# Token-to-partition mapping by thirds in a fused patch-embedding, attention and feed-forward kernel

## Chip, cores and metric

The kernel runs on one core of one Trainium2 chip. The metric is the device time of one execution in microseconds (us); lower is better. Three executions of the kernel before took 957.22 to 958.01 us, with a median of 957.93 us.

## What is computed

A batch of 8 sequences of 708 tokens with 128 channels each. The first 196 tokens of a sequence are image patches (a 224 x 224 image of 3 channels cut in 14 x 14 patches of 768 values, times a 768 x 128 weight, plus a bias); the other 512 are rows gathered from a table by token number. Two residual blocks follow:

```python
h = concatenate([patches @ w.T + b, table[x_txt]])        # 196 + 512 tokens
h = h + attention(layernorm(h))       # 8 heads of 16, relative position scores, shifted by row
h = h + ffn(layernorm(h))             # Haar transform over token pairs and channel pairs
```

The attention's position scores are shifted relative to one another row by row before they are added to the content scores. The feed-forward block takes tokens in pairs (2i, 2i + 1): it averages the pair and neighbouring channels to a low band, runs that through two layers with a GELU and gives the change back to both tokens of the pair. So both tokens of a pair have to be in the same partition.

## The kernel before

All is in fp32, but for the query, key and position packs, which are split in three bf16 parts. A sequence of 708 tokens lies in tiles of 118 partitions x 6 tokens x 128 channels: token 6p + j is in partition p, place j (`h`, `normed`, `fin_h` and others). The attention runs by **slots**: a batch has 48 slots, one for each of 8 heads (two units of four) and 6 steps of 128 query rows. In slot n

- TensorE computes position scores 18 slots ahead (L703, into `ps_pos`), this slot's content scores (L715, into `ps_key`), turns the shifted scores of slot n - 2 in six transposes (L727), weighs the values of an earlier group of eight slots (L742, six slots of each eight), and runs one side job, if the slot has one;
- ScalarE copies the position scores out (L933), takes exponentials of the turned scores (L953), stores a pair of heads' raw position scores to HBM every second slot (L942), and runs its side jobs;
- VectorE adds the shifted position scores and finds the row maximum (L1200), subtracts it (L1204), and runs its side jobs;
- SyncE loads the shifted scores from HBM (L376) and the query and key packs;
- GpSimd runs everything in `batch` of its block in a fixed order: bias, copies of h, the index and patch loads, six gathers, splits, centring, normalising, the store of the result (`store_result`, L491), `spread_v`.

Side jobs are pinned to slots by tables of constants (`AT_EMB`, `AT_EMB_TURN`, ...), written out by hand and the same for each engine. Each engine takes its work in program order. All side jobs share one PSUM bank, `ps_side` of 2 KB per partition, so a job waits in `fill` until the one before is emptied. While the slots of batch b run, side jobs finish b - 1 (projection, second norm, feed-forward), prepare the scores of b + 1, and embed and normalise b + 2.

The parts that the change touches, in the order of their slots:

- **Slots 34 and 35**, `embed` (L604): the patch product of b + 2, channels in partitions, 196 columns. `bias_embedding` (L859) copies it to `emb_t`.
- **Slots 37 and 38**, `turn_embedding` (L617) and `place_embedding` (L1070, L1072, L1074): image tokens j, j + 6, ... are every sixth column of `emb_t`, for each of the six places. Three transposes of 32 or 33 columns go to the bank in each of the two slots, and VectorE copies them into partitions 0 to 32 of `h`: one copy of 33 x 384 in slot 37, one of 32 x 384 and one of 1 x 128 in slot 38. The text tokens of partitions 32 to 117 come by six gathers of 86 rows (L447), one for each place.
- **Slots 46 and 47**, `turn_normed` (L624) and `take_normed` (L872): six transposes of 118 x 128, three in each slot, and a copy by ScalarE after each three into `normed_t`, channels in partitions, tokens in order. As tokens 6p + j lie six apart, the copy writes with a step of six elements (24 bytes).
- **Slots 9, 10 and 11**, `turn_heads` (L650): twelve transposes, four in each slot, whose weights are every sixth column of `out_t`.
- **After slot 44**, `result` (L1168 to L1185) and `store_result` (L491): 118 rows of 3072 bytes to HBM. GpSimd waits for its landing (L493) before it goes on to `spread_v`, and from there to the next batch.

Before batch 0 a preamble does the same steps for batches 0 and 1, with free PSUM banks for batch 0.

Of the kernel before, what the change touches and what calls it, by code (L numbers as in the profile page):

```python
# [40 lines left out]
BATCH = 8  # L41
# [77 lines left out]
SIDE = {"emb": 1, "emb_turn": 2, "norm_turn": 2, "proj": 4, "v": 2, "heads": 3, "back": 2, "out": 2,  # L119
        "low": 1, "fc1": 4, "fc2": 1}  # L120
CHUNKS = HID // 128
LOWS = TILES // 2
SPLITS = (0, 1)
# [31 lines left out]
AT_EMB_TURN = (37, 38)  # L155
# [24 lines left out]
def layer(nc, io, out):  # L180
# [3 lines left out]
    with ExitStack() as ctx:  # L184
# [45 lines left out]
        index = sb("index", [TP - IMG // TILES, TILES], I32)  # L230
# [198 lines left out]
        def _(pool):  # L429
            def ask_rows(b):  # L430
# [3 lines left out]
                pool.dma_start(index[:], io["index"][b, IMG // TILES:]).then_inc(index_in, 16)  # L434
# [5 lines left out]
            def gather_rows(b):  # L440
# [5 lines left out]
                for j in range(TILES):  # L446
                    pool.indirect_dma_start(  # L447
                        h[IMG // TILES:, j, :], None, io["table"],
                        bass.IndirectOffsetOnAxis(ap=index[:, j:j + 1], axis=0),
                    ).then_inc(gathered, 16)  # L450
# [5 lines left out]
            def keep_h(b):  # L456
                pool.wait_ge(emptied["emb_turn"], reached("emb_turn", b, 1))
# [128 lines left out]
        def _(pe):  # L586
# [56 lines left out]
            def turn_heads(b, c, bank=None):  # L643
# [110 lines left out]
            def side_jobs(b, n):  # L754
# [12 lines left out]
                if after and n in AT_EMB_TURN:  # L767
                    turn_embedding(b + 2, AT_EMB_TURN.index(n))
# [28 lines left out]
            for a in range(2):  # L797
                turn_embedding(0, a, free_emb[a])
# [20 lines left out]
            for n in range(LEAD):  # L819
# [7 lines left out]
                if n in (EARLY_TURN, EARLY_TURN + 1):  # L827
# [517 lines left out]
```

## Time and profile before

| | |
|---|---|
| Runs | 957.22, 957.93, 958.01 us |
| Profiled execution, whole | 961.95 us |
| Its span in the trace | 960.1 us |
| TensorE (matmul) busy | 856.3 us, 89% |
| VectorE busy | 725.6 us, 76% |
| ScalarE busy | 690.9 us, 72% |
| GpSimd busy | 261.0 us, 27% |
| Chain that ended last | TensorE 67%, VectorE 14%, ScalarE 6%, DMA 5% |
| Mean DMA traffic | 305 GB/s, 292.64 MB |

The page divides the span in 40 equal slices of 24 us and shows in each the busy share of each engine in tenths. The chain that ended last is followed back from the last instruction, each time to what released it; a line that never stands in it could be slower at no cost. One batch of the middle takes 106.8 us: the same piece of the chain comes back at 354.14, 460.97 and 567.72 us. The examples below are mostly from the piece between 460 and 530 us, where slots 34 to 47 of one batch and 0 to 17 of the next lie. A matmul's end is modelled and matmuls overlap, so its share of a slot is best read from the start of the next group.

### The profile page before, as it was taken

The numbers are of one execution on the slowest core, as the hardware profiler recorded it, in microseconds if no ns is written. First come the engines' busy times: TensorE is split into PE (matmuls) and PEld (weight loads), VectorE is DVE, ScalarE is ACT, GpSimd is POOL, SyncE is SP. The second block draws the span as 40 slices with busy tenths as digits, with TensorE's granted clock in tenths as the row PEclk, the third lists the DMA queues.
The fourth block names the chain that finished last, engine by engine and source line by source line (L and its number), as shares of the span: only waits on it lengthen the run. The fifth ranks groups of instructions, "written<-read, shape, count | busy, mean of one in ns | idle before, by whom it ended". The sixth has DMA issues, their size and how long they took to land.

```text
span 960.1 us, 19722 instructions
## 1 busy us (share of the span) xinstructions
PE 856.3 (89%) x7026; PEld 545.6 (57%) x7026; DVE 725.6 (76%) x1395; ACT 690.9 (72%) x992; POOL 261.0 (27%) x207
## 2 busy tenths in 40 slices
PE   3549999999999999999999999999999989998854
PEld 2325655665666656665666556665656556664543
DVE  4217788888788878888788878888788867889631
ACT  2347877877878787887878787887878777786411
POOL 6524112522135312432135212522031210110011
PEclk9667999999999999999999999999999989999965
DMA  4599998999899998999899998999899979998100
GB/s 131 140 330 337 383 369 282 384 375 365 270 353 356 376 301 286 373 372 350 269 367 362 374 297 303 374 361 351 266 373 343 359 252 304 374 386 290 29 11 15
DMA packets 131983, 292.64 MB, mean 305 GB/s; under 512 B 17290, under 2 KB 37368, under 8 KB 131888
## 3 DMA queue, kind: packets, MB, share of 16 engines
q1 hardware_dynamic: 75312, 150.73, 47.7%
q10 hardware_dynamic: 49152, 130.70, 36.1%
q0 software_dynamic: 7424, 9.97, 3.6%
q8 instruction: 57, 0.93, 0.4%
q14 instruction: 38, 0.31, 0.1%
HBM read 139.12 MB, written 133.58 MB: 284 GB/s over the span
## 4 chain that ended last, share of the span: by engine, by line
PE 67%; DVE 14%; ACT 6%; DMA 5%; issue 4%; POOL 1%; SPq 1%; DVEq 0%; ACTq 0%; POOLq 0%
PE ps_turn L727 19%; PE ps_out L742 13%; PE ps_key L715 10%; PE ps_pos L703 10%; DVE s_shifted L1200 7%; DVE s_shifted L1204 3%; PE ps_side L604 2%; PE ps_side L679 2%; DMA scratch_raw<-s_raw 2%; ACT s_raw L933 2%; PE ps_side L632 2%; DMA s_shifted<-scratch_raw 1%; PE ps_side L689 1%; ACT s_probs_t L953 1%; PE ps_side L650 1%
## 5 line engine op out<-in xcount | busy, mean ns | idle before, releaser
L1200 DVE CUSTOM_DVE_ANT_0 s_shifted<-ps_key,s_shifted 128x708 f32<-128x708 f32 (+1 forms) x384 | 342.7, 893 | 128.6 <-PE ps_key L715 121.3
L953 ACT ACTIVATE s_probs_t<-ps_turn 118x768 f32<-118x768 f32 (+1 forms) x384 | 292.2, 761 | 88.1 <-PE ps_turn L727 73.7
L933 ACT ACTIVATE s_raw<-ps_pos 128x708 f32<-128x708 f32 (+1 forms) x375 | 286.1, 763 | 75.1 <-PE ps_pos L703 63.6
L727 PE MATMUL ps_turn<-s_ident,s_shifted 128*118 128x128 f32 (+1 forms) x2304 | 299.9, 266 | 13.4 <-ACT s_probs_t L953 10.7
L727 PEld LDWEIGHTS ps_turn<-s_ident,s_shifted 128*118 128x118 f32 (+1 forms) x2304 | 256.1, 137 | 55.4 <-issue 22.4
L1204 DVE TENSOR_SCALAR s_shifted<-s_shifted,s_top 128x708 f32<-128x708 f32 (+1 forms) x384 | 270.4, 704 | 13.7
L703 PE MATMUL ps_pos<-s_pos_pack,s_q_pack 99*128 99x354 bf16 (+1 forms) x750 | 181.0, 323 | 19.3 <-ACT s_raw L933 13.3
L715 PE MATMUL ps_key<-s_k_pack,s_q_pack 96*128 96x354 bf16 (+1 forms) x768 | 183.0, 319 | 14.3 <-DVE s_top L1200 12.5
L742 PE MATMUL ps_out<-s_probs_t,s_v_ones 118*32 118x256 f32 (+1 forms) x2304 | 175.4, 378 | 0.6 <-ACT s_probs_t L953 0.6
L703 PEld LDWEIGHTS ps_pos<-s_pos_pack,s_q_pack 99*128 99x128 bf16 (+1 forms) x750 | 60.2, 103 | 99.2 <-issue 56.6
L715 PEld LDWEIGHTS ps_key<-s_k_pack,s_q_pack 96*128 96x128 bf16 (+1 forms) x768 | 68.6, 101 | 81.4 <-DVE s_top L1200 47.0
L447 POOL DMA_INDIRECT s_h<-table,s_index x48 | 72.2, 1504 | 52.4 <-issue 52.4
L742 PEld LDWEIGHTS ps_out<-s_probs_t,s_v_ones 118*32 118x32 f32 x2304 | 46.4, 108 | 47.1 <-issue 43.3
L509 POOL TENSOR_TENSOR s_normed<-s_h,s_mean 118x768 f32<-118x768 f32 x7 | 10.3, 1471 | 117.7 <-DVE s_mean L1083 117.7
L501 POOL TENSOR_TENSOR s_parts<-s_scratch,s_parts 128x708 bf16<-128x708 f32 x14 | 21.5, 1535 | 69.8 <-ACT s_parts L898 69.8
L499 POOL TENSOR_TENSOR s_scratch<-s_heads,s_parts 128x708 f32<-128x708 f32 x7 | 10.7, 1531 | 95.5 <-ACT s_parts L894 95.5
L491 POOL DMA_DIRECT2D out<-s_fin_h x8 | 7.0, 875 | 105.3 <-DVE s_fin_h L1185 105.3
L518 POOL TENSOR_TENSOR s_heads<-s_fin_h,s_fin_mean 118x768 f32<-118x768 f32 x8 | 11.8, 1470 | 80.5 <-DVE s_fin_mean L1142 80.5
L604 PE MATMUL ps_side<-s_patches,s_tok_w 128*128 128x196 f32 x96 | 23.7, 394 | 8.7 <-DMA s_patches<-patches 8.7
L1200 DVE DVE_READ_ACCUMULATOR2_ANT s_top<- 128x1 f32 (+1 forms) x384 | 31.4, 82 | 0.0
L689 PEld LDWEIGHTS ps_side<-s_fc_t,s_hidden 128*118 128x118 f32 x168 | 20.6, 182 | 11.5 <-issue 11.5
L604 PEld LDWEIGHTS ps_side<-s_patches,s_tok_w 128*128 128x128 f32 x96 | 19.2, 225 | 13.9 <-issue 13.6
(157 smaller groups left out, 669.4 us busy)
## 6 DMA issues: line engine op xcount, KB each, us to landing
scratch_raw<-s_raw ACTq DMA_DIRECT2D x160, 709.0 KB, 8.2
s_shifted<-scratch_raw SPq DMA_DIRECT2D x160, 708.0 KB, 8.6
scratch_raw<-s_raw ACTq DMA_DIRECT2D x32, 443.1 KB, 6.3
s_shifted<-scratch_raw SPq DMA_DIRECT2D x32, 442.5 KB, 6.9
s_k_pack<-s_parts SPq DMA_DIRECT2D x96, 88.5 KB, 5.7
s_patches<-patches POOLq DMA_DIRECT2D x8, 588.0 KB, 7.6
s_q_pack<-s_parts SPq DMA_DIRECT2D x96, 48.0 KB, 4.7
s_q_pack<-s_parts SPq DMA_DIRECT2D x96, 40.5 KB, 5.7
```

Source lines behind the costliest of these rows:

```text
L447: pool.indirect_dma_start(h[IMG // TILES:, j, :], None, io["table"], bass.IndirectOffsetOnAxis(ap=index[:, j:j + 1], axis=0),).then_inc(ga ...
L501: pool.tensor_tensor(parts[t][:, 2, :], rest, parts[t][:, 1, :], ALU.subtract).then_inc(third_part, 1)
L604: last = pe.matmul(ps_side[:, 0:IMG], tok_w[:, c, :], patches[:, c, :], start=(c == 0), stop=(c == KP - 1))
L689: last = pe.matmul(ps_side[0:TP, s * LOW:(s + 1) * LOW], hidden[:, c, s * TP:(s + 1) * TP], fc2_t[:, c, :], start=(c == 0), stop=(c == CHU ...
L703: last = pe.matmul(bank[0:rows, a, 0:HALF], q_pack[g][:, hh, t * ROWS:t * ROWS + rows], pos_pack[:, g * GROUP + hh, a * HALF:(a + 1) * HAL ...
L715: last = pe.matmul(ps_key[0:rows, a, 0:HALF], q_pack[g][0:PACKED, hh, t * ROWS:t * ROWS + rows], k_pack[g][:, hh, a * HALF:(a + 1) * HALF] ...
L727: last = pe.transpose(tiles3(ps_turn, ROWS)[0:TP, j // 3, j % 3, 0:rows], shifted[n // GROUP % SHIFT_RING][0:rows, hh, j * TP:(j + 1) * TP ...
L742: last = pe.matmul(ps_out[hh * VW:(hh + 1) * VW, 0:cols_], v_ones[u % UNITS][:, j, hh, :], probs_t[m % 2][0:TP, hh, j, 0:cols_], start=(j ...
L933: act.activation(raw[w % RAW_RING][0:rows, hh, 1:SEQ + 1].rearrange("p (a n) -> p a n", a=2), bank[0:rows, :, 0:HALF], ACT.Copy).then_inc( ...
L953: act.activation(probs_t[m % 2][0:TP, hh, :, at:at + rows].rearrange("p (a b) n -> p a b n", a=2), tiles3(ps_turn, ROWS)[0:TP, :, :, 0:row ...
L1200: dve.tensor_tensor_reduce(out=both, in0=ps_key[0:rows, :, 0:HALF], in1=both, scale=1.0, scalar=-3.0e38, op0=ALU.add, op1=ALU.max, accum_o ...
L1204: dve.tensor_scalar(tile[0:rows, hh, :], tile[0:rows, hh, :], top[0:rows, hh:hh + 1], None, ALU.subtract).then_inc(lowered, 1)
```

## The change

Token 236s + 2p + r (s from 0 to 2, r 0 or 1) is now in partition p, place 2s + r: each third of 236 tokens lies in two places. Pairs stay together. The 196 image tokens are then rows 0 to 97 of places 0 and 1. Their two transposes are one job in slot 37; one copy of 98 x 256 places them. Two gathers fetch 20 rows each (partitions 98 to 117 of places 0 and 1), four fetch 118. `turn_normed` turns four places in slot 46 and two in slot 47, and the copies write with a step of two elements. `turn_heads` takes every second column. The result is stored in three runs of 1024 bytes for each partition. The order of the work on each engine is otherwise unchanged. The host lays the indices out anew, with those of places 0 and 1 rolled to the first rows.

```diff
-SIDE = {"emb": 1, "emb_turn": 2, "norm_turn": 2, ...
+SIDE = {"emb": 1, "emb_turn": 1, "norm_turn": 2, ...
+SPAN = SEQ // LOWS
+WHOLE = IMG // 2
+FOUR = 4
-AT_EMB_TURN = (37, 38)
+AT_EMB_TURN = 37
-        index = sb("index", [TP - IMG // TILES, TILES], I32)
+        index = sb("index", [TP, TILES], I32)
...
                 for j in range(TILES):
+                    at = WHOLE if j < 2 else 0
                     pool.indirect_dma_start(
-                        h[IMG // TILES:, j, :], None, io["table"],
-                        bass.IndirectOffsetOnAxis(ap=index[:, j:j + 1], axis=0),
+                        h[at:, j, :], None, io["table"],
+                        bass.IndirectOffsetOnAxis(ap=index[0:TP - at, j:j + 1], axis=0),
                     ).then_inc(gathered, 16)
...
-                pool.dma_start(out[b].rearrange("(p j) c -> p j c", j=TILES), fin_h[:]
-                               ).then_inc(result_stored, 16)
+                pool.dma_start(out[b].rearrange("(s p r) c -> p s r c", s=LOWS, r=2),
+                               fin_h[:].rearrange("p (s r) c -> p s r c", r=2)).then_inc(result_stored, 16)
...
-            def turn_embedding(b, a, bank=None):
-                bank = fill("emb_turn", b, a, bank)
+            def turn_embedding(b, bank=None):
+                bank = fill("emb_turn", b, 0, bank)
                 pe.wait_ge(emptied["emb"], reached("emb", b))
                 alone(pe)
-                for i in range(3):
-                    j = 3 * a + i
-                    n = (IMG - j + TILES - 1) // TILES
-                    last = pe.transpose(three(CH, bank)[0:n, i, :], emb_t[:, j:IMG:TILES], ident[:])
+                for r in range(2):
+                    last = pe.transpose(three(CH, bank)[0:WHOLE, r, :], emb_t[:, r:IMG:2], ident[:])
...
-                for i in range(3):
-                    last = pe.transpose(three(TP, bank)[:, i, :], normed[:, 3 * a + i, :], ident[0:TP, 0:TP])
+                for i in range((FOUR, TILES - FOUR)[a]):
+                    last = pe.transpose(bank[:, i * TP:(i + 1) * TP], normed[:, FOUR * a + i, :], ident[0:TP, 0:TP])
...
-                        last = pe.transpose(bank[0:TP, at:at + 128], out_t[g][:, 2 * c + i:SEQ:TILES], ident[:])
+                        last = pe.transpose(bank[0:TP, at:at + 128], out_t[g][:, SPAN * c + i:SPAN * (c + 1):2], ident[:])
...
-                act.activation(normed_t[:].rearrange("c (p a b) -> c a b p", a=2, b=3)[:, a], three(TP, bank),
+                bank = ps_side[:] if bank is None else bank
+                n_s = (FOUR, TILES - FOUR)[a] // 2
+                act.activation(normed_t[:].rearrange("c (s p r) -> c s r p", s=LOWS, r=2)[:, 2 * a:2 * a + n_s],
+                               bank[:, 0:2 * n_s * TP].rearrange("c (s r p) -> c s r p", s=n_s, r=2),
                                ACT.Copy).then_inc(emptied["norm_turn"], 1)
...
-            def place_embedding(b, a, bank=None):
+            def place_embedding(b, bank=None):
                 dve.wait_ge(gathered, count(b, 16 * TILES, 16 * TILES))
-                dve.wait_ge(filled["emb_turn"], reached("emb_turn", b, a))
-                whole = IMG // TILES
-                if a == 0:
-                    last = dve.tensor_copy(h[0:whole + 1, 0:3, :], three(CH, bank)[0:whole + 1])
-                else:
-                    dve.tensor_copy(h[0:whole, 3:6, :], three(CH, bank)[0:whole])
-                    rest_tiles = IMG % TILES - 3
-                    last = dve.tensor_copy(h[whole:whole + 1, 3:3 + rest_tiles, :],
-                                           three(CH, bank)[whole:whole + 1, 0:rest_tiles])
-                last.then_inc(emptied["emb_turn"], 1)
+                dve.wait_ge(filled["emb_turn"], reached("emb_turn", b))
+                dve.tensor_copy(h[0:WHOLE, 0:2, :], three(CH, bank)[0:WHOLE, 0:2]).then_inc(emptied["emb_turn"], 1)
```

The rest of the diff follows from this: the calls of the two functions lose their loop over a, and the waits on `emb_turn` count one job for each batch.

## Rows read from the trace of the kernel before

**Rows 1.** Page, busy time and slices: one engine's totals, then DMA share by slice.

```profile
PE 856.3 (89%) x7026; PEld 545.6 (57%) x7026; DVE 725.6 (76%) x1395; ACT 690.9 (72%) x992; POOL 261.0 (27%) x207
...
DMA  4599998999899998999899998999899979998100
```

**Rows 2.** Chain that ended last, 466 to 500 us: start, us, what.

```profile
472.53 0.49 PE ps_side L617 x3
...
473.11 0.55 DVE s_h L1072
473.67 0.28 DVE s_h L1074
...
473.98 0.90 DVE s_shifted L1200
...
493.03 0.32 ACT s_normed_t L872
...
493.64 0.82 ACT s_raw L933
```

**Rows 3.** Timeline of TensorE, 460 to 580 us: start, us, engine, line, operation.

```profile
468.52 0.47 PE L715 MATMUL ps_key<-s_k_pack,s_q_pack 96*128 96x354 bf16 x2
...
472.46 0.54 PE L617 MATMUL ps_side<-s_ident,s_emb_t 128*33 128x128 f32 x3
472.84 0.47 PE L703 MATMUL ps_pos<-s_pos_pack,s_q_pack 99*128 99x354 bf16 x2
473.14 0.47 PE L715 MATMUL ps_key<-s_k_pack,s_q_pack 96*128 96x354 bf16 x2
...
494.51 0.48 PE L703 MATMUL ps_pos<-s_pos_pack,s_q_pack 99*128 99x354 bf16 x2 [0.54 <-ACT s_raw L933]
...
514.15 0.77 PE L650 MATMUL ps_side<-s_ident,s_out_t 128*118 128x128 f32 x4
514.75 0.47 PE L703 MATMUL ps_pos<-s_pos_pack,s_q_pack 99*128 99x354 bf16 x2
```

**Rows 4.** Timeline of VectorE, 464 to 500 us, one row.

```profile
469.13 0.90 DVE L1200 CUSTOM_DVE_ANT_0 s_shifted<-ps_key,s_shifted 128x708 f32<-128x708 f32 x1 [1.67 <-PE ps_key L715]
```

**Rows 5.** Groups by line and shape: count | busy us, mean ns | idle before.

```profile
L872 ACT ACTIVATE s_normed_t<-ps_side 128x354 f32<-128x354 f32 x15 | 12.3, 822 | 15.7 <-PE ps_side L624 15.7
...
L1070 DVE COPY s_h<-ps_side 33x384 f32<-33x384 f32 x8 | 4.4, 550 | 13.5 <-PE ps_side L617 12.7
...
L909 ACT ACTIVATE s_hidden<-ps_side 128x354 f32<-128x354 f32 x14 | 6.5, 463 | 1.1 <-PE ps_side L657 0.4
```

**Rows 6.** Instructions of L1158 and L1177: ns min/median/max, first and last start.

```profile
L1158 DVE TENSOR_TENSOR s_low<-s_hidden x8: 357/358/1840, 227.5 to 938.8; 118x192 f32<-118x192 f32 x8
...
L1177 DVE SCALAR_TENSOR_TENSOR s_delta<-s_low,s_delta x8: 357/358/359, 273.0 to 952.7; 118x192 f32<-118x192 f32 x8
```

**Rows 7.** Chain that ended last, preamble, one row.

```profile
29.11 1.42 ACT s_normed_t L872 x2
```

**Rows 8.** Page, DMA queues and issues: KB each, median us to landing.

```profile
q10 hardware_dynamic: 49152, 130.70, 36.1%
q0 software_dynamic: 7424, 9.97, 3.6%
...
scratch_raw<-s_raw ACTq DMA_DIRECT2D x160, 709.0 KB, 8.2
...
scratch_raw<-s_raw ACTq DMA_DIRECT2D x32, 443.1 KB, 6.3
```

**Rows 9.** Instructions of L491, the result's store: its landing.

```profile
DMA to landing us min/median/max: 3.2/7.2/7.7
```

**Rows 10.** Timelines of GpSimd and ScalarE around slots 12 to 14.

```profile
518.69 1.56 POOL L499 TENSOR_TENSOR s_scratch<-s_normed,s_parts 128x708 f32<-128x708 f32 x1
...
523.39 0.78 ACT L898 ACTIVATE s_parts<-s_scratch 128x708 bf16<-128x708 f32 x1
```

**Rows 11.** Waits on DMA, 100 to 960 us: total us, times, longest.

```profile
DVE s_shifted L1200 <- DMA s_shifted<-scratch_raw: 1.1, 2, 0.6
```

More of the change, by code:

```diff
@@ L115, in spread_to @@
     return ap.unsqueeze(axis).broadcast_to(shape)
-SIDE = {"emb": 1, "emb_turn": 2, "norm_turn": 2, "proj": 4, "v": 2, "heads": 3, "back": 2, "out": 2,
+SIDE = {"emb": 1, "emb_turn": 1, "norm_turn": 2, "proj": 4, "v": 2, "heads": 3, "back": 2, "out": 2,
         "low": 1, "fc1": 4, "fc2": 1}
@@ L433, in ask_rows @@
                 alone(pool)
-                pool.dma_start(index[:], io["index"][b, IMG // TILES:]).then_inc(index_in, 16)
+                pool.dma_start(index[:], io["index"][b]).then_inc(index_in, 16)
                 if (used := reached("emb", b - 1)) is not None:
@@ L456, in keep_h @@
             def keep_h(b):
-                pool.wait_ge(emptied["emb_turn"], reached("emb_turn", b, 1))
+                pool.wait_ge(emptied["emb_turn"], reached("emb_turn", b))
                 if (used := count(b, 1, 0)) is not None:
@@ L766, in side_jobs @@
                     embed(b + 2, AT_EMB.index(n))
-                if after and n in AT_EMB_TURN:
-                    turn_embedding(b + 2, AT_EMB_TURN.index(n))
+                if after and n == AT_EMB_TURN:
+                    turn_embedding(b + 2)
                 if before and n == AT_LOW:
@@ L796, in _ @@
             last.then_inc(pos_projected, 1)
-            for a in range(2):
-                turn_embedding(0, a, free_emb[a])
+            turn_embedding(0, free_emb[0])
             pe.wait_ge(less_u_ok, 1)
@@ L826, in _ @@
                     embed(1, n - EARLY_EMB)
-                if n in (EARLY_TURN, EARLY_TURN + 1):
-                    turn_embedding(1, n - EARLY_TURN)
+                if n == EARLY_TURN:
+                    turn_embedding(1)
                 if n >= LEAD - 2:
@@ L856, in bias_embedding @@
                 act.wait_ge(filled["emb"], reached("emb", b))
-                if (used := reached("emb_turn", b - 1, 1)) is not None:
+                if (used := reached("emb_turn", b - 1)) is not None:
                     act.wait_ge(filled["emb_turn"], used)
@@ L1062, in _ @@
             fin = Tally(fin_step, FIN_STEPS)
-            def place_embedding(b, a, bank=None):
+            def place_embedding(b, bank=None):
                 dve.wait_ge(gathered, count(b, 16 * TILES, 16 * TILES))
-                dve.wait_ge(filled["emb_turn"], reached("emb_turn", b, a))
-                whole = IMG // TILES
-                if a == 0:
-                    last = dve.tensor_copy(h[0:whole + 1, 0:3, :], three(CH, bank)[0:whole + 1])
-                else:
-                    dve.tensor_copy(h[0:whole, 3:6, :], three(CH, bank)[0:whole])
-                    rest_tiles = IMG % TILES - 3
-                    last = dve.tensor_copy(h[whole:whole + 1, 3:3 + rest_tiles, :],
-                                           three(CH, bank)[whole:whole + 1, 0:rest_tiles])
-                last.then_inc(emptied["emb_turn"], 1)
+                dve.wait_ge(filled["emb_turn"], reached("emb_turn", b))
+                dve.tensor_copy(h[0:WHOLE, 0:2, :], three(CH, bank)[0:WHOLE, 0:2]).then_inc(emptied["emb_turn"], 1)
             def means_of(b):
                 means.start(b)
-                dve.wait_ge(emptied["emb_turn"], reached("emb_turn", b, 1))
+                dve.wait_ge(emptied["emb_turn"], reached("emb_turn", b))
                 m = means.inc(dve.reduce_sum(total[:], h[:], AXIS_X))
@@ L1216, in side_jobs @@
                     fin_variance(b - 1)
-                if after and n in AT_EMB_TURN:
-                    place_embedding(b + 2, AT_EMB_TURN.index(n))
+                if after and n == AT_EMB_TURN:
+                    place_embedding(b + 2)
                 if before and n == AT_FIN_LOW:
@@ L1245, in _ @@
                               ).then_inc(third_part, 1)
-            for a in range(2):
-                place_embedding(0, a, free_emb[a])
+            place_embedding(0, free_emb[0])
             means_of(0)
@@ L1253, in _ @@
             split_first_keys()
-            for a in range(2):
-                place_embedding(1, a)
+            place_embedding(1)
             means_of(1)
@@ L1313 @@
     w_qkv = np.asarray(inputs["L0_attn_Wqkv"])
-    index = np.zeros((BATCH, SEQ), np.int32)
-    index[:, IMG:] = np.asarray(inputs["x_txt"])
+    tokens = np.zeros((BATCH, SEQ), np.int32)
+    tokens[:, IMG:] = np.asarray(inputs["x_txt"])
+    tokens = tokens.reshape(BATCH, LOWS, TP, 2).transpose(0, 2, 1, 3).reshape(BATCH, TP, TILES)
+    index = np.concatenate([np.roll(tokens[:, :, 0:2], -WHOLE, axis=1), tokens[:, :, 2:]], axis=2)
     arrays = {
         "patches": patches,
-        "index": index.reshape(BATCH, TP, TILES),
+        "index": index,
         "table": np.asarray(inputs["L0_txt_w"]),
```

## The prediction

> **What bounds the kernel now.** I read the page first. TensorE is busy 89% of the span, VectorE 76%, ScalarE 72%, and the DMA engines stand at eight or nine tenths in nearly every slice [rows 1]. So TensorE is the first suspect and DMA the second. A share says nothing of one slot, so the chain that ended last comes next, in the stretch of a middle batch that holds the slots the change touches. It runs through TensorE in most slots, and leaves it at two places that matter here. In slot 38 it goes from the second embedding job (L617) to the two copies (L1072, L1074), on to L1200, and stays on VectorE for three slots. In slot 47 it goes through the second `take_normed` (L872) to the position copy (L933) [rows 2]. Both are work that the change shrinks. The timeline then gives pitches: one job of three transposes in slot 38 moves the next score from 472.46 to 472.84, 0.38 us; `turn_heads` takes 0.60 us for four, and TensorE idles 0.54 us for ScalarE in slot 1 [rows 3].
>
> All is reckoned against the profiled execution (961.95 us, span 960.1). The median of the runs, 957.93, is 4.0 us lower; I take the saving off the median unscaled.
>
> **Embedding turn and placing, slots 37 and 38, batches 2 to 7 (six times).** TensorE: six transposes become two. At 0.127 us each (0.38 / 3) slot 37 gets 0.13 us shorter and slot 38 loses 0.38: 0.51 us. The weights are wider (98 columns for 33), but a transpose's pitch is set by the 128 columns that pass, and L650 with 118 columns takes 0.15, so at most 0.05 us is given back; I take none. VectorE: copies of 0.55 [rows 5], 0.55 and 0.28 [rows 2] go, 1.38 us; one copy of 256 elements per partition comes. Between 128 elements (0.28) and 384 (0.55) it is 0.41. VectorE saves 0.97 us. What of it lies on the path? L1200 of slot 39 starts at 473.98, right behind the copies [rows 2]. With them gone it waits for its scores: L715 at 473.14 starts 0.51 earlier, at 472.63, and L1200 follows a fresh L715 by 0.61 (468.52 in [rows 3], 469.13 in [rows 4]), so at 473.24. That is 0.74 us earlier. From there the chain is on VectorE, and each piece moves along. Where it returns to TensorE in slot 42, TensorE has 0.51 of its own plus the waits on VectorE that disappear, so it doesn't hold the gain back. I take 0.75 x 6 = **4.5 us**. Below, it is TensorE's 0.51 x 6 = 3.1; above, VectorE's whole 0.97 x 6 = 5.8.
>
> **`take_normed`, slots 46 and 47.** The copy that writes at a step of 24 bytes takes 822 ns; a copy of the same size without a step takes 463 [rows 5]. The step costs 0.36 us. The new copies, 472 and 236 elements, write at 8 bytes. No ScalarE write at that step is in the trace. The nearest row is VectorE's L1158, which reads both inputs at 8 bytes: 358 ns, as much as L1177 of the same size without a step [rows 6]. So I take the penalty as gone: 0.93 us for both instead of 1.64. The other bound is no relief, 1.64 again.
>
> The Trainium skill (SBUF — State Buffer, its note on SBUF cachelines) says that two accesses to the same 16-byte line run at full bandwidth and one to each line doesn't; by it the sum is the 0.93. The 24-byte copy agrees with it, and no row here shows an 8-byte write.
>
> TensorE's part is neutral: four transposes and two for three and three. In slot 47 the second copy shrinks by more than the first would, as it has 236 elements, and L933 follows it directly (493.64) [rows 2]. TensorE idled 0.54 us for L933 in slot 1 [rows 3]; the scores that L933 reads are themselves just made, so not all of that goes. I take half, 0.25 x 6 = **1.5 us**; bounds 0 (the longer first copy delays the slot and cancels it) and 3.2.
>
> **`turn_heads`.** Four transposes in 0.60 us, 0.15 each, against 0.127 for L617 with few columns of weights [rows 3]. If weights at 8 bytes load as fast as unstepped ones, 0.09 for each full job, about 0.2 for a batch. Seven batches in the slots, 1.4; VectorE is close behind there, so **1.1 us**, bounds 0 and 1.9. The last batch's twelve run after the slots; none is counted.
>
> **Preamble.** For batch 0 the two copies make 1.42 us of the chain [rows 7]. The first starts 0.2 later (a fourth transpose), both end some 0.45 earlier. Batch 1's two copies (slots 16 and 17 ahead of the loop) give about 0.4. The embedding jobs of the preamble give nothing: ScalarE's position copies set the pace there, and the first gathers end ahead of what GpSimd waits for next. **0.8 us**, bounds 0 and 1.3.
>
> **Gathers.** Still six; 516 rows become 512, index loads get 32 rows more. By a cost for each gather and for each row, it is the same time on GpSimd. Nothing; a GpSimd order 0.5 us later is covered by the slack below.
>
> **The result's store.** The same 354 KB go in 354 pieces of 1 KB instead of 118 of 3 KB. Landing takes 7.2 us [rows 9], and GpSimd waits for it. Queued behind it are `spread_v`, the bias, two copies of h, the index load and its landing, the gathers, and then the split L499, which ends at 520.25. ScalarE wants its result at 523.39 (L898) [rows 10]: 3.1 us of slack, and some 0.45 less once the other engines are earlier: 2.7 us. How much later does the store land? By bytes, not at all. By pieces, from 160 to 256 pieces the score stores go from 6.3 to 8.2 us [rows 8], 20 ns for a piece of 2.8 KB, so 236 more pieces are 4.7 us at most. A piece's own time is 36.1% x 16 x 960 us / 49152 = 113 ns for 2.8 KB and 3.6% x 16 x 960 / 7424 = 74 ns for the small ones on GpSimd's queue [rows 8]: weighing by that, 354 x 13 ns - 118 x 20 ns = 2.2 us. That is hidden, by 0.5 us. If it weren't, four batches would pay the excess (the stores of batches 0 to 3, each with gathers behind it). The last store is exposed: (22 x 74 - 7.4 x 113) ns for each DMA engine, **0.8 us longer**; bounds 0 and 4.7.
>
> **Sum.** 4.5 + 1.5 + 1.1 + 0.8 - 0.8 = 7.1 us. The profiled execution would take 954.9 us, and the median **950.8 us**, 0.7% less.
>
> **Rivals.**
> 1. *The store lands too late (ends slower).* Its place is L493 on GpSimd, its price the landing beyond 2.7 us more, four times over, and it decides against the change once the landing is some 4.5 us longer: (4.5 - 2.7) x 4 = 7.2 us eat all. If landing doubles to 14.4, the price is 4.5 x 4 = 18 us, and the time 969. For it: three times the pieces on DMA engines that are never idle [rows 1]. Against: the bound of 4.7 by pieces of nearly three times the size [rows 8]. The Trainium skill (DMA: Bandwidth & Descriptors, Queues, rings and completion order) has each DMA engine go round its queues packet by packet, which would make 22 turns in place of 7. No row shows the turns.
> 2. *Transfers set the pace.* VectorE waited for shifted scores twice, 1.1 us in all [rows 11], both in batch 1, slots 15 to 17, where shares stand at nine. If every batch that begins 1 us earlier waits there for its scores as long, the loop gives nothing and only the preamble stays, less the store: 957.9. Against: from batch 2 on there is no such wait.
> 3. *The 8-byte step costs as the 24-byte one.* Then the copies, the heads and the preamble give nothing: 4.5 - 0.8 = 3.7 us, 954.2.
> 4. *VectorE has more on the path than I see*, so that all 0.97 us count, and the whole idle in slot 1: 5.8 + 3.2 + 1.9 + 1.3 = 12.2, 946.
> The change does what it says in every place; a build that keeps six transposes isn't a rival.
>
> **How the numbers follow.** The forecast, with its neighbours within 2 us, has 0.55; rival 3 0.14, rival 4 0.10, rival 2 0.09, rival 1 0.09 (two parts in three of it end over 0.2% slower), and small losses of several kinds 0.03. The 0.2%, 1.9 us, is about what a measurement of this kernel can tell from no change. Faster by more: forecast, rivals 3 and 4 and 0.04 of the partial cases of 2, 0.83. Same: 0.10, most of rival 2 and the mild end of rival 1. Slower: 0.07. For eight in ten the range takes in rival 3 and most of 4, and half-way cases of 2: 946.8 to 955.8.
>
> **What would show it.** One L617 group of two transposes in slot 37 and one copy of about 0.41 us; L1200 of slot 39 without copies ahead of it; L872 at about 0.56 and 0.36 us (over 0.9 for the first is rival 3); an L650 pitch of 0.50 for four; L898 still ahead of its turn in slot 14 with L499 done; the store's landing at 9 to 10 us; DVE waits on `s_shifted` no longer than 1 to 2 us in all; a batch of 105.7 us instead of 106.8. I am wrong if ScalarE waits for L499, if the copies keep 0.8 us, or if a batch still takes 106.8 us.

## The result: slower by 6%

| | before | after |
|---|---|---|
| Median of the runs on one chip | 957.97 us (4 runs) | 1016.95 us (4 runs, 1012.8 to 1020.5) |
| Ratio, 95% interval | | 1.060 (1.057 to 1.063) |
| Profiled execution, whole | 961.95 us | 1016.14 us |
| Its span | 960.1 us | 1014.3 us |
| Mean granted clock of TensorE | 0.948 | 0.927 |

The change costs 59 us by the medians and 54.2 us between the profiled executions. The prediction said 950.8 us.

**The page after**, first its busy times and slices (against [rows 1]), then its queues (against [rows 8]), and two groups of its costliest instructions:

```profile
PE 860.4 (85%) x6994; PEld 544.7 (54%) x6994; DVE 714.7 (70%) x1379; ACT 687.6 (68%) x992; POOL 269.5 (27%) x207
...
DMA  4599999998998989979897899989899979997100
...
q10 hardware_dynamic: 49152, 130.70, 34.2%
q0 software_dynamic: 12416, 10.03, 3.8%
...
L496 POOL DMA_DIRECT2D out<-s_fin_h x8 | 19.9, 2491 | 106.7 <-DVE s_fin_h L1182 106.7
L903 ACT ACTIVATE s_parts<-s_scratch 128x708 bf16<-128x708 f32 x15 | 11.9, 793 | 46.0 <-POOL s_scratch L504 45.2
```

The engines have little more to do: TensorE is busy 4 us longer, VectorE 11 us less, and GpSimd 8.5 us longer (its eight issues of the store take 19.9 us where they took 7.0). So nearly all of the 54 us of span is idle time, and the last row says where: ScalarE stood 45.2 us at L903, which copies the first part of a pack in slot 14, for GpSimd's split L504. Before, the split was done ahead of its turn [rows 10]. What made GpSimd late is in the waits of 100 to 960 us (first us in all, times, longest) and in the store's own instructions (against [rows 9]):

```profile
POOL s_v_ones L484 <- DMA out<-s_fin_h: 117.8, 6, 20.7
...
ACT s_parts L903 <- POOL s_scratch L504: 45.2, 4, 14.0
```

```profile
L496 POOL DMA_DIRECT2D out<-s_fin_h x8: 2373/2507/2541, 269.9 to 999.8; - x8
...
DMA to landing us min/median/max: 13.0/21.4/23.1
```

The landing of the result's store, counted from the start of its issue on GpSimd, went from 7.2 to 21.4 us (medians), and even the one that runs with nothing beside it, at the end, from 3.2 to 13.0. Six stores of this stretch are waited for, 39.1 us in all before and 117.8 now, so each wait is 13 us longer. Here is one, GpSimd's timeline from 500 us on:

```profile
506.42 2.51 POOL L496 DMA_DIRECT2D out<-s_fin_h  x1 [3.39 <-DVE s_fin_h L1182]
529.18 0.50 POOL L484 COPY s_v_ones<-s_v_rows 118x384 f32<-118x384 f32 x1 [20.25 <-DMA out<-s_fin_h]
529.65 2.10 POOL L490 TENSOR_TENSOR s_fin_h<-s_h_now,s_b_proj 118x768 f32<-118x768 f32 x1
...
533.71 0.89 POOL L438 DMA_DIRECT2D s_index<-index  x1
...
542.76 1.23 POOL L452 DMA_INDIRECT s_h<-table,s_index  x1 [7.59 <-DMA s_index<-index]
...
551.38 1.64 POOL L452 DMA_INDIRECT s_h<-table,s_index  x1 [0.30 <-issue]
553.05 1.53 POOL L504 TENSOR_TENSOR s_scratch<-s_normed,s_parts 128x708 f32<-128x708 f32 x1
```

From the store at 506.42 the reader can go down the queue that the prediction named: 20.25 us for the landing, then the value rows, the bias, the copies, 7.59 us for the indices, six gathers, and the split at 553.05. It stood at 518.69 in [rows 10]; part of the difference comes from the batches before this one, which were late in the same way. ScalarE and TensorE then, from their timelines:

```profile
554.62 0.79 ACT L903 ACTIVATE s_parts<-s_scratch 128x708 bf16<-128x708 f32 x1 [13.96 <-POOL s_scratch L504]
```

```profile
555.82 0.85 PE L660 MATMUL ps_side<-s_ident,s_heads 118*128 118x118 f32 x3 [13.14 <-ACT s_hidden L914]
...
557.65 1.48 PE L730 MATMUL ps_turn<-s_ident,s_shifted 128*118 128x128 f32 x6
...
563.73 0.82 PE L730 MATMUL ps_turn<-s_ident,s_shifted 128*118 128x128 f32 x6
```

```profile
553.00:565.00 12.00, 9.18 (x53) 7.21 (x53) 5.03 (x11) 7.34 (x12) 3.52 (x4) 0.61 0.38 110
```

TensorE idles for 13.14 us, and when it goes on, six transposes take 1.48 us at 557.65 against 0.82 at 563.73. The last view gives stretches (length, busy time of each engine, granted clock, DMA share, GB/s): after the idle time the clock is granted at 0.61 of 2.4 GHz on average, that is for most of these 12 us at 1.2 GHz. In the kernel before it is 1.00 from 510 to 540 us, where these slots lie. By the trace's clock records, after has it at 1.2 GHz for 10.2, 13.7, 17.1 and 10.2 us around its four waits; before has it at 2.4 GHz from 82 to 785 us without a break.

**Where the 54.2 us lie.** Cut the two traces at the placing copy of each batch (L1070 before, L1073 after). It starts at 151.17 and 148.00 us: the part ahead got 3.2 us shorter. The five pitches between the six copies of the slots are 105.77, 107.02, 106.83, 106.75 and 106.74 us before, and 104.20, 117.36, 119.21, 122.19 and 117.01 after: 46.9 us more in all, 48.4 of them in the four batches with a late split. From the last copy to the end it is 275.8 before and 286.3 after, 10.5 more; the last store, issued 5.4 us ahead of the end before (954.70 of 960.1) and 14.5 after (999.8 of 1014.3), makes 9.1 of that. The four batches had also gained some 0.8 us each (below), so what they lost is 51.6: 45.2 of it is ScalarE's wait (9.9, 11.6, 14.0 and 9.7 us), and the 6.4 that remain, 1.6 for a batch, come in the slots right behind the wait, where the clock is low. No run takes the clock's part of them by itself.

### The profile page after: what moved, and what is told of

It is laid out like the page before. It is cut to its first block and busy times, and to the rows that moved or that the text cites. A ratio compares the mean times of both kernels' runs of the same rounds, so it can differ in the third digit from the quotient of the medians.

```text
span 1014.3 us, 19626 instructions
## 1 busy us (share of the span) xinstructions
PE 860.4 (85%) x6994; PEld 544.7 (54%) x6994; DVE 714.7 (70%) x1379; ACT 687.6 (68%) x992; POOL 269.5 (27%) x207
## 3 DMA queue, kind: packets, MB, share of 16 engines
q10 hardware_dynamic: 49152, 130.70, 34.2%
q0 software_dynamic: 12416, 10.03, 3.8%
## 5 line engine op out<-in xcount | busy, mean ns | idle before, releaser
L1197 DVE CUSTOM_DVE_ANT_0 s_shifted<-ps_key,s_shifted 128x708 f32<-128x708 f32 (+1 forms) x384 | 342.8, 893 | 186.8 <-PE ps_key L718 176.5
L730 PE MATMUL ps_turn<-s_ident,s_shifted 128*118 128x128 f32 (+1 forms) x2304 | 303.8, 269 | 12.7 <-ACT s_probs_t L958 11.5
L730 PEld LDWEIGHTS ps_turn<-s_ident,s_shifted 128*118 128x118 f32 (+1 forms) x2304 | 258.7, 139 | 57.3 <-issue 24.7
L1201 DVE TENSOR_SCALAR s_shifted<-s_shifted,s_top 128x708 f32<-128x708 f32 (+1 forms) x384 | 265.6, 692 | 13.7
L706 PE MATMUL ps_pos<-s_pos_pack,s_q_pack 99*128 99x354 bf16 (+1 forms) x750 | 183.5, 327 | 19.0 <-ACT s_raw L938 11.8
L452 POOL DMA_INDIRECT s_h<-table,s_index x48 | 68.8, 1433 | 51.0 <-DMA s_index<-index 38.8
L496 POOL DMA_DIRECT2D out<-s_fin_h x8 | 19.9, 2491 | 106.7 <-DVE s_fin_h L1182 106.7
L660 PE MATMUL ps_side<-s_ident,s_heads 118*128 118x118 f32 x42 | 8.6, 323 | 42.0 <-ACT s_hidden L914 42.0
L903 ACT ACTIVATE s_parts<-s_scratch 128x708 bf16<-128x708 f32 x15 | 11.9, 793 | 46.0 <-POOL s_scratch L504 45.2
L484 POOL COPY s_v_ones<-s_v_rows 118x384 f32<-118x384 f32 x16 | 9.6, 600 | 117.8 <-DMA out<-s_fin_h 117.8
L506 POOL TENSOR_TENSOR s_parts<-s_scratch,s_parts 128x708 bf16<-128x708 f32 x14 | 21.4, 1529 | 57.0 <-ACT s_parts L903 57.0
L504 POOL TENSOR_TENSOR s_scratch<-s_heads,s_parts 128x708 f32<-128x708 f32 x7 | 10.7, 1529 | 95.4 <-ACT s_parts L899 95.4
L1197 DVE DVE_READ_ACCUMULATOR2_ANT s_top<- 128x1 f32 (+1 forms) x384 | 31.4, 82 | 0.0
```

The lines of the kernel that those rows point to most:

```text
L452: pool.indirect_dma_start(h[at:, j, :], None, io["table"], bass.IndirectOffsetOnAxis(ap=index[0:TP - at, j:j + 1], axis=0),).then_inc(gath ...
L496: pool.dma_start(out[b].rearrange("(s p r) c -> p s r c", s=LOWS, r=2), fin_h[:].rearrange("p (s r) c -> p s r c", r=2)).then_inc(result_s ...
L506: pool.tensor_tensor(parts[t][:, 2, :], rest, parts[t][:, 1, :], ALU.subtract).then_inc(third_part, 1)
L706: last = pe.matmul(bank[0:rows, a, 0:HALF], q_pack[g][:, hh, t * ROWS:t * ROWS + rows], pos_pack[:, g * GROUP + hh, a * HALF:(a + 1) * HAL ...
L730: last = pe.transpose(tiles3(ps_turn, ROWS)[0:TP, j // 3, j % 3, 0:rows], shifted[n // GROUP % SHIFT_RING][0:rows, hh, j * TP:(j + 1) * TP ...
L1197: dve.tensor_tensor_reduce(out=both, in0=ps_key[0:rows, :, 0:HALF], in1=both, scale=1.0, scalar=-3.0e38, op0=ALU.add, op1=ALU.max, accum_o ...
```

## Experiments

All ran beside the kernel before on the same chip. The time before was 957.73, 959.45 or 959.53 us on the three chips used, and ratios are taken round by round, so they need not be those of the medians. e1, e2, e7, e8 and e9 use the old mapping in one step and the new one in another, so tokens or rows of `out` come in another order than the reference's; the amount and the shapes of the work are those of before or after. A landing is given as the profile's view has it, which takes the completions sixteen at a time. Where a store is cut in several DMAs these need not be of one DMA, so the time from the first issue to the last completion stands beside it, from the completions that the trace records.

### Is it the store? e1 and e2

e1 is after with the store as before:

```diff
-dma_start(out[b].rearrange("(s p r) c -> p s r c", s=LOWS, r=2),
-          fin_h[:].rearrange("p (s r) c -> p s r c", r=2))
+dma_start(out[b].rearrange("(p j) c -> p j c", j=TILES), fin_h[:])
```

> The changed kernel with the result stored as before (118 pieces of 3072 bytes; the rows of the result lie in another order in HBM, all work on the chip is the same). Theory A: the whole loss is the store, which lands after 21.4 us instead of 7.2 and holds GpSimd, and through L504 ScalarE. Then the landing is 7 to 8 us, ScalarE never waits for L504, and the time is what the prediction gave for the other parts, 951 plus or minus 3 us. Rival B: the gathers of 118 rows, the larger index load or the wider image rows hold GpSimd. Then the waits of 14 us in slot 14 stay, and the time stays above 1005 us.

e2 is before with the same edit the other way.

> The kernel before with the store's new pattern alone (rows of the result lie in another order). Theory A: landing about 21 us, four waits of ScalarE for the split L499 of some 10 to 14 us each, and 1010 to 1020 us: the change's loss without the change. Rival B: below 965 us.

e1 took 954.73 us, ratio 0.995 (0.993 to 0.997); e2 1018.84 us, 1.062 (1.057 to 1.067). In e2 the landing is 13.0/20.9/23.2 us and ScalarE waits 35.7 us, four times, at its L898 (8.9 us each, where 10 to 14 were expected); in e1 that wait is gone:

```profile
L496 POOL DMA_DIRECT2D out<-s_fin_h x8: 609/960/968, 272.3 to 949.2; - x8
...
DMA to landing us min/median/max: 3.2/6.9/8.0
```

So the store makes all of the loss, with or without the rest of the change, and the rest gains 0.5%, 4.7 us by the ratio (2.7 to 6.6; the medians differ by 3.0). e1 was expected at 951 us, plus or minus 3, and ends 0.7 us above that. The issue on GpSimd too went from 0.96 to 2.5 us.

### Pieces, or how the instruction writes them? e3

```diff
-out[b].rearrange("(s p r) c -> p s r c", ...), fin_h[:].rearrange("p (s r) c -> p s r c", r=2)
+out[b].rearrange("(s p r) c -> p s (r c)", ...), fin_h[:].rearrange("p (s r) c -> p s (r c)", r=2)
```

> The changed kernel with the pair's two rows written as one run (s p r) c -> p s (r c). The traffic on GpSimd's queue says that the new pattern makes some 708 pieces of 512 bytes, not 354 of 1024. If this form makes 354 pieces and landing goes by their number (118 to 7.2 us, 708 to 21.4: 24 ns each), it lands after 12.9 us, 3 us beyond the slack in each of four batches and some 4 us at the end: 965 to 970 us. If only pieces as small as 512 bytes are slow, it lands at 8 to 9 us and the time is 951 to 954 us. If the two forms give the same pieces, 1017 us.

1017.12 us, landing 13.0/21.7/23.1, and 12416 packets on GpSimd's queue again: both forms are the same DMA. The packets did raise a question. Without the store that queue carries 6528 (e4, below). e1 has 7168, 80 for a store; after has 12416, 736 for a store, for 354 pieces.

The trace keeps start, duration and size of each packet, and they answer it. A store of after is 88 packets of 4096 bytes and 2 of 1024, which are the data, 616 of 16 bytes and 30 of 4. A store of before is 59 packets of 6144 bytes and 21 of 4 or 8. So on this queue a packet is not a piece: the 118 runs of 3 KB travel as 59 packets, the 354 runs of 1 KB as 90, and what has multiplied is the packets of 16 bytes. Those take 11 ns each, and of the last store the latest starts at 1005.59 us, while its data go on to 1012.45. What they carry, the trace doesn't say.

### Another queue: e4, and what its count gave away

ScalarE issues the store in slot 47 and GpSimd only waits for it:

```diff
+            def store_result(b):
+                act.wait_ge(result_ok, count(b, 1, 1))
+                act.dma_start(out[b].rearrange("(s p r) c -> p s r c", s=LOWS, r=2),
+                              fin_h[:].rearrange("p (s r) c -> p s r c", r=2)).then_inc(result_stored, 16)
...
+                if before and n == AT_STORE:
+                    store_result(b - 1)
```

> The changed kernel with the same store issued from ScalarE's queue in slot 47; GpSimd only waits for the landing. If many pieces are slow on any queue, landing stays near 20 us and the time near 1017. If it is GpSimd's software queue that is slow with them, landing is 8 to 10 us and the time 951 to 956 us (0.4 us of ScalarE for each issue, and the store starts about 5 us later).

1018.56 us, ratio 1.063 (1.060 to 1.066): no better, and this time by another way. The queue of the score stores, then ScalarE's timeline behind the store:

```profile
q10 hardware_dynamic: 52000, 133.60, 35.4%
```

```profile
390.19 0.28 ACTq L950 DMA_DIRECT2D out<-s_fin_h  x1
...
393.02 8.62 ACTq L944 DMA_DIRECT2D scratch_raw<-s_raw  x1
401.75 0.76 ACT L935 ACTIVATE s_raw<-ps_pos 68x708 f32<-68x708 f32 x1 [8.39 <-issue]
```

The issue of the next store on that queue, 0.38 us otherwise, is held for 8.62 us. Six of them are held so, for 7.7 to 9.4 us, and ScalarE's waits of this kind make 50.3 us in all. And the queue can be counted. The score stores alone make 49152 = 160 x 256 + 32 x 160 + 192 x 16: each has its pieces and 16 more packets. The result's eight stores add 2848, 356 each: 354 packets of 1 KB, one for each piece, and **2** more, of 4 bytes. (So the pieces aren't the 708 of 512 bytes that e3's expectation took from the traffic.) The 16 more are what a store of 128 or 80 rows has, the result's store of 118 has two. 118 is 2 x 59: it has no larger divisor up to 16.

The Trainium skill (DMA: Bandwidth & Descriptors, "Why a DMA increments its semaphore by 16 and not by 1") says that a DMA from a hardware queue is cut over the largest number of engines, 16 at most, that divides the slowest dimension of both sides, and that each engine used posts one completion. This count agrees with it, 16 and 2. On GpSimd's queue completions tell nothing of this kind: the trace has 16 of them for every store, of before and of after.

### The number of engines alone: e11, e6, e12

The same 354 pieces, the store cut in two at a partition that leaves one part divisible by 16, or by 4 only:

```diff
-dma_start(out[b].rearrange("(s p r) c -> p s r c", s=LOWS, r=2), fin_h[:]...).then_inc(result_stored, 16)
-wait_ge(result_stored, count(b, 16, 16))
+for lo, hi in ((0, 112), (112, TP)):        # e12: 116
+    dma_start(out[b].rearrange("(s p r) c -> p s r c", ...)[lo:hi], fin_h[lo:hi]...).then_inc(result_stored, 16)
+wait_ge(result_stored, count(b, 32, 32))
```

e11 is e4 with this, on ScalarE's queue; e6 and e12 are on GpSimd's.

> e4's store from ScalarE's queue, cut at 112 partitions. On this queue the count of packets showed for e4 354 pieces and 2 completions for each store, against 16 for each score store: two DMA engines. Theory K: 112 rows go to sixteen, so the queue counts 354 pieces and some 16 + 2 to 6 completions; the store lands within 10 us, the next score store isn't held for 8.6 us, and the time falls from 1018 to 957 to 966 us (the store starts 5 us later than GpSimd's, which is more than the slack). Theory P: as many pieces, so no change, over 1010 us.

> The changed kernel's own store pattern, cut by partitions in two stores, of 112 = 16 x 7 and of 6. The pieces stay as many and as small. Theory K (few engines): 118 = 2 x 59 can be dealt evenly to two DMA engines only, and the store's 354 KB go through two; with 112 rows all sixteen serve, landing is 7 to 11 us and the time 953 to 960 us. Theory P (many pieces): nothing changes, landing over 18 us, 1010 to 1020 us. The rule of the Trainium skill (DMA: Bandwidth & Descriptors, Why a DMA increments its semaphore by 16 and not by 1) picks the largest number of engines up to 16 that divides the slowest dimension of both sides; by it 118 gives 2 and 112 gives 16.

> The changed kernel's own store pattern, cut at 116 = 4 x 29 partitions. Theory K: four engines carry 116 rows. Landing as a + b / engines, through 21.4 us with two and 7.0 with sixteen in the loop, and 13.0 and 3.0 at the end, gives 13 us in the loop and 7.3 at the end: (13.2 - 7.2 - 2.9) x 4 = 12 us in the loop and 4 at the end above e5's 955.3, 968 to 975 us. If any cut into two stores helps (a limit of a single DMA), it is like e6, 955 to 960 us. Theory P: over 1010 us.

In the table, "counted" is by the packets of the hardware queue; the 2, 4 and 16 on GpSimd's queue are read from the engines that are busy at once, below, and those of the small parts there are inferred.

| store | queue | DMA engines | landing, median (longest) | first issue to last completion, median | ScalarE's wait for the split | time |
|---|---|---|---|---|---|---|
| after | GpSimd | 2 | 21.4 (23.1) us | 21.4 us | 45.2 us | 1016.95 us |
| e12, 116 + 2 | GpSimd | 4 + 2 (2 inferred) | 7.7 (13.3) | 14.0 | 13.8 | 977.38, ratio 1.019 (1.014 to 1.023) |
| e6, 112 + 6 | GpSimd | 16 + 6 (6 inferred) | 6.9 (7.7) | 7.8 | none | 958.72, ratio 0.999 (0.996 to 1.001) |
| e4 | ScalarE | 2 (counted) | | 16.8 | 5.5, and 50.3 for the issue | 1018.56 |
| e11, 112 + 6 | ScalarE | 16 + 6 (counted) | | 9.5 | 5.4 | 969.33, ratio 1.011 (1.009 to 1.013) |

e11 first, beside e4, as there the packets of data stay the same, 354 of 1 KB, and the engines change (with them the number of DMAs, from one to two, of which below):

```profile
q10 hardware_dynamic: 52160, 133.60, 37.1%
```

```profile
L944 ACTq DMA_DIRECT2D scratch_raw<-s_raw x192: 311/382/454, 43.7 to 884.1; - x192
```

That is 376 for a store, 354 pieces and 16 + 6; the pieces are the same, the held issue is gone (454 ns at most, 9352 in e4), and so are 49 us. The number of pieces doesn't explain it, the number of engines does. e11 was expected at 957 to 966 us and missed that by 3: VectorE waited 5.4 us for shifted scores and ScalarE 5.4 us for the split.

On GpSimd's queue the engines show in how many of them are busy at once. The last store has the DMA engines to itself, so the DMA share of a stretch within it, times 16, is the number that works on it. Here are after, e4, e12, e6 and before, in this order (length, no compute engine busy, granted clock, DMA share, GB/s):

```profile
1006.00:1012.00 6.00, 0.00 (x0) 0.00 (x0) 0.00 (x0) 0.00 (x0) 0.00 (x0) 0.50 0.13 45
1006.00:1013.00 7.00, 0.00 (x0) 0.00 (x0) 0.00 (x0) 0.00 (x0) 0.00 (x0) 0.50 0.13 43
966.00:968.00 2.00, 0.00 (x0) 0.00 (x0) 0.00 (x0) 0.00 (x0) 0.00 (x0) 0.50 0.23 66
953.00:954.20 1.20, 0.00 (x0) 0.00 (x0) 0.00 (x0) 0.00 (x0) 0.00 (x0) 0.50 0.84 239
956.00:957.30 1.30, 0.00 (x0) 0.00 (x0) 0.00 (x0) 0.00 (x0) 0.00 (x0) 0.50 0.85 227
```

0.13 is two engines, on GpSimd's queue as on ScalarE's, 0.23 is 3.7, 0.84 and 0.85 are 13 to 14. The packets say the same: after's data run two at a time for 8.6 of the 9.3 us from the first to the last, end to end in two trains of 165 ns a packet, and in its six stores among the slots more than two overlap for 0.05 us at most. In e12 there are four for most of the time, in e6 and in before up to 15 or 16. So the contiguous store of 118 partitions isn't confined to two engines, the one in three blocks is. The dose fits: 177, 87 and 21 KB for each engine go with 21.4, 14.0 and 7.8 us. It also answers whether any cut in two would have helped: e12 is cut in two as e6 is, and lands between. By its expectation it should have taken 968 to 975 us; it took 2.4 more.

### What did the other parts bring? e7, e8, e9

e7 is after with the norm turn, its copies, the head turn and the store as before, so that only the embedding and the gathers have changed. e8 is before with the new turn and copies, e9 before with the new head turn:

```diff
 e8
-for i in range(3): ... pe.transpose(three(TP, bank)[:, i, :], normed[:, 3 * a + i, :], ...)
+for i in range((FOUR, TILES - FOUR)[a]): ... pe.transpose(bank[:, i * TP:(i + 1) * TP], normed[:, FOUR * a + i, :], ...)
-act.activation(normed_t[:].rearrange("c (p a b) -> c a b p", a=2, b=3)[:, a], ...)
+act.activation(normed_t[:].rearrange("c (s p r) -> c s r p", s=LOWS, r=2)[:, 2 * a:2 * a + n_s], ...)
 e9
-pe.transpose(bank[0:TP, at:at + 128], out_t[g][:, 2 * c + i:SEQ:TILES], ident[:])
+pe.transpose(bank[0:TP, at:at + 128], out_t[g][:, SPAN * c + i:SPAN * (c + 1):2], ident[:])
```

> The embedding's part alone on the kernel before: one job of two transposes, one copy, gathers of 20 and 118 rows, the larger index; norm turn, head turn and store as before (so tokens are in the wrong order from the second norm turn on). In e1's middle batch slots 37 to 42 gained 0.66 us. If that is this part's, 0.66 x 6 = 4.0 us: 953.5 to 955 us, and e1's whole gain is nearly all from here. If e1's gain is the preamble's, whose landing of the first score stores varies by 3 us from kernel to kernel, the time is near 957.

> The norm turn and its copies alone on the kernel before (four and two, writing at a step of 8 bytes; tokens in the wrong order from there). The copies take 0.60 and 0.39 us instead of 0.82 twice. My prediction gave this 1.5 us in the loop and 0.4 in the preamble, 956.0; e1's middle batch showed 0.12 us a batch, 0.7 in all: 957 us, the same within the noise of a run.

> The head turn alone on the kernel before (weights at every second column; tokens in the wrong order from there). In e1 its load took 187 ns instead of 218, and the slots 9 to 12 gained 0.12 us, which were gone by slot 14, where VectorE decides. My prediction gave it 1.1 us; by e1 it is nothing: the same as before within 0.2%, 957 to 960 us beside the 959.45 of the last series.

e7: 957.69 us beside 959.45, ratio 0.997 (0.994 to 0.999). e8: 959.42 beside 959.45, 0.999 (0.997 to 1.001). e9: 959.12, 1.000 (0.999 to 1.001). Three measurements, of which only e7's is off 1: it saves 3.3 us, where 4.0 were expected. Differences so small are better read slot by slot, by the starts of the row maximum (L1200, L1197) in the same slot of two traces. Against before, e1 gains 0.67 us in slots 37 to 41 of each of the six batches that have the job, e7 as much, and e8 0.12 at slots 46 and 47. e9's heads gain 0.12 at slots 9 to 12 and give it back at 14. The slots of the embedding job in e1's timeline of VectorE, to be laid beside [rows 2]:

```profile
467.54 0.42 DVE L1073 COPY s_h<-ps_side 98x256 f32<-98x256 f32 x1
468.18 0.90 DVE L1197 CUSTOM_DVE_ANT_0 s_shifted<-ps_key,s_shifted 128x708 f32<-128x708 f32 x1 [0.21 <-PE ps_key L718]
...
470.13 0.90 DVE L1197 CUSTOM_DVE_ANT_0 s_shifted<-ps_key,s_shifted 128x708 f32<-128x708 f32 x1 [0.42 <-PE ps_key L718]
```

One copy of 0.42 us; and in slot 39 VectorE waits 0.42 us for its scores instead of running two copies.

The other rows that the prediction costed, from after's instructions (ns min/median/max); before's copies are in [rows 5], and the last row here is before's weight load:

```profile
L876 ACT ACTIVATE s_normed_t<-ps_side x15: 380/583/623, 28.7 to 749.7; 128x472 f32<-128x472 f32 x8, 128x236 f32<-128x236 f32 x7
...
L653 PEld LDWEIGHTS ps_side<-s_ident,s_out_t x84: 185/187/208, 186.4 to 881.1; 128*118 128x118 f32 x84
L650 PEld LDWEIGHTS ps_side<-s_ident,s_out_t x84: 199/218/229, 190.2 to 837.1; 128*118 128x118 f32 x84
```

### A store that does it: e5

One store for each third, each of them a contiguous 118 KB block of `out`:

```diff
+for s in range(LOWS):
+    pool.dma_start(out[b, s * SPAN:(s + 1) * SPAN].rearrange("(p r) c -> p (r c)", r=2),
+                   fin_h[:].rearrange("p (s r) c -> p s (r c)", r=2)[:, s]).then_inc(result_stored, 16)
+pool.wait_ge(result_stored, count(b, 48, 48))
```

> The changed kernel with one store for each third: 118 rows of 1024 bytes that are one contiguous block of HBM, the result in its right place. All theories of the slow store (the pattern of three dimensions goes to few DMA engines; its pieces are too many) say that this form is as quick as the old one: landing of the last of the three 7 to 9 us (two more issues of 0.6 to 1 us each in between), no wait of ScalarE for L504, 953 to 957 us, with e1's 954.7 as the mark. If it is the pieces of 1024 bytes that are slow, it lands at 12 us or more and takes over 965 us.

955.34 us, ratio 0.996 (0.993 to 0.998) where after has 1.060: the fastest of the versions that keep tokens and rows in their order, and faster than both kernels.

```profile
L497 POOL DMA_DIRECT2D out<-s_fin_h x24: 530/570/981, 273.8 to 948.4; - x24
...
DMA to landing us min/median/max: 2.1/6.0/7.1
```

Again 118 partitions with three runs of 1 KB each, but a landing of 6.0 us, and 7.8 from the first issue to the last completion. Three issues cost 1.9 us on GpSimd, less than the one of after. Up to 16 data packets run at once here. A partition count of 118 is thus not slow in itself on this queue: the form whose HBM side is one contiguous block, in e1 and three times in e5, isn't.

## The prediction, step by step

- **What bounds the kernel**: TensorE, with VectorE behind the embedding copies. At the place, e1 and e7 bear out the part on VectorE: the gain comes in slots 37 to 41.
- **Embedding**, 0.75 us for a batch: 0.67 measured. The copy, reckoned at 0.41, takes 0.42; L1200 of slot 39 waits for its scores, as said. A small miss of size.
- **`take_normed`**: the two copies were put at 0.93 us together and take 0.58 and 0.38. The step of 8 bytes costs next to nothing, as said, and rival 3 falls. What of it reaches the path was put at 0.25 us and is 0.12. The Trainium skill's rule on SBUF cachelines (SBUF — State Buffer) agrees: two elements for each line were enough.
- **`turn_heads`**: the weights do load faster, 187 ns for 218 before, but 1.1 us were predicted for the path, and slot by slot e9 gives its 0.12 back. Its time, within 0.15% of before, can't tell 1.1 us from nothing by itself.
- **The gathers**: nothing, and in e7, which has them too, no slot but the embedding's gains. 20 rows take 0.92 us, 118 rows 1.64.
- **Sum without the store**: 7.9 us (7.1 + 0.8) predicted; e1 gives 4.7 by its ratio. Its profiled execution shows how that is made: 3.1 us ahead of the first copy of the slots, 0.6 over five pitches, 1.9 from the last one to the end. The 3.1 can't be booked to the change, as ScalarE's wait for the landing of the first score stores differs from one execution to another (3.6 us before, 0.8 in e1, 3.1 in e5); e5 has the same instructions as e1 up to there, and places the embedding at 151.63, 0.5 us later than before. Of the pitches, the middle one gains 0.76, as it should; the first loses 0.84, as VectorE waits 2.6 us for shifted scores there. That is rival 2 in small, in the batch where the prediction placed it. e7 has 3.7 us of such waits, e5 1.0.
- **The result's store: the step that failed.** "How much later does the store land? By bytes, not at all. By pieces, [...] 236 more pieces are 4.7 us at most." It landed 14.2 us later, three times the upper bound. What was taken for granted is that the pieces go to all 16 DMA engines, as in "22 x 74 - 7.4 x 113", where 22 is 354 / 16. They go to two, 177 KB each. The count of pieces was off too: on this queue the data are 59 packets before and 90 after, so "236 more pieces" are 31 more packets of data. Its price of 74 ns, an average over packets of 4 bytes to 6 KB, times 177 makes 13.1 us, and the last store landed after 13.0; that is luck, as 3.3 of the 13.0 pass from the start of the issue to the first data packet, and the data themselves take 9.3, 53 ns for a KB. The rows of the score stores, on which the bound was built, are all from stores of 128 or 80 partitions, which 16 divides; no row of before has a store in several blocks with 118. A bound from the nearest rows has to vary what the new instruction varies: here not only the number of pieces, but the partition count together with the form.
- **Rival 1** came about, at its place (GpSimd's wait behind the store, then ScalarE at the split, in four batches) and close to its price: (14.2 - 2.7) x 4 = 46 us, and 45.2 are in the waits, though its own reason was the number of pieces on busy DMA engines. What that formula left out is the last store, 9.1 us at the end, and the 6.4 us behind the waits, at the low clock. It had a chance of 0.09, held down by the same bound.

## What to carry to other kernels

Before a store changes its form, ask into how many DMA engines it goes, and read it from the DMA share where it runs alone: for 118 partitions in three blocks it was two, and one DMA of 354 KB took 21 us instead of 7. Cut it into contiguous blocks (e5) or at a multiple of 16 partitions (e6), and look at the landing first when a layout changes. A wait behind a store in a fixed order has a slack that can be read from the trace; beyond it, every microsecond is paid once for each batch, and here the long waits cost 1.6 us each beyond their length, with TensorE resuming at 1.2 GHz.

## Hardware behaviour that was not expected

- **One count of runs, three landings.** 354 runs of 1 KB take a median of 21.4 us on two DMA engines, 14.0 on four and two, and 7.8 on sixteen and six, from the first issue to the last completion.
- **The same 118 partitions go to two DMA engines in three blocks, and to 13 or more in one** (DMA share 0.13 and 0.85). Why the contiguous form is dealt otherwise, no run shows.
- **A DMA on two engines holds its hardware queue's next issue** for 7.7 to 9.4 us (e4); two DMAs on sixteen and six don't (e11). Why wasn't tried.
- **VectorE and GpSimd hold each other up, and some tenths of a microsecond decide who pays.** The subtraction L1204 / L1201 / L1203 takes 0.59 us alone. Before, then e5, in the same slots, behind the landing of the store:

```profile
496.38 0.70 DVE L1204 TENSOR_SCALAR s_shifted<-s_shifted,s_top 128x708 f32<-128x708 f32 x1
496.67 2.09 POOL L485 TENSOR_TENSOR s_fin_h<-s_h_now,s_b_proj 118x768 f32<-118x768 f32 x1
```

```profile
495.81 1.81 POOL L490 TENSOR_TENSOR s_fin_h<-s_h_now,s_b_proj 118x768 f32<-118x768 f32 x1
...
496.08 1.93 DVE L1203 TENSOR_SCALAR s_shifted<-s_shifted,s_top 128x708 f32<-128x708 f32 x1
```

  Where VectorE is first, GpSimd's addition takes 2.09 us, and the subtraction 0.70; where GpSimd is first, it takes 1.81 and the subtraction 1.93. In the next slot of e5 0.73 us of the lead over before is gone, and e1 loses 1.04 us at the same place one batch earlier (its subtraction takes 1.86 at 387.62 us). This is part of why gains of 0.7 us in slots 37 to 41 don't add up over the batches; how much of it in all wasn't isolated by a run. The Trainium skill (Trainium Architecture — The Big Picture, "What this means for kernel authors") calls the port that the two share an exclusive lock, and the rows are in line with that: the one that starts second takes longer, the subtraction by 1.34 us, the addition by 0.28.
